# Moving two of three row-number look-ups out of relational attention, into the dense pass and edge attention

**Profiler page.** The page is one execution under the profiler, slowest core; times in us unless marked ns, Lnnn a source line. Parts: engine busy times, 40 slices in busy tenths (PEclk is TensorE's granted clock), DMA queues, the critical chain, the costliest instruction groups (busy, mean ns, idle before and its releaser), DMA issues. The chain is left out here.

```text
span 7899.4 us, 87971 instructions
## 1 busy us (share of the span) xinstructions
PE 5216.6 (66%) x21252; PEld 3487.6 (44%) x21252; DVE 5417.5 (69%) x13262; ACT 2082.5 (26%) x3444; POOL 3979.5 (50%) x3679
## 2 busy tenths in 40 slices
PE   4666489958888888888535588787788653351111
PEld 1333255536666666666423344444555443251100
DVE  9888668858888888888778744444788734533333
ACT  0111156634444444444200122222111110120000
POOL 0555334445444444444134444343555576677777
PEclk9888799966666767676566799899889865555555
DMA  1111168821111111110134444444444368873333
GB/s 8 36 37 37 56 249 296 295 87 20 22 21 21 22 21 22 20 23 19 16 108 143 130 139 143 128 140 130 138 141 145 120 203 209 204 206 98 82 82 72
DMA packets 516557, 807.59 MB, mean 102 GB/s; under 512 B 201132, under 2 KB 211404, under 8 KB 516303
## 3 DMA queue, kind: packets, MB, share of 16 engines
q1 hardware_dynamic: 375309, 592.17, 24.0%
q0 software_dynamic: 112896, 162.60, 9.9%
q10 hardware_dynamic: 28224, 51.39, 1.7%
HBM read 525.15 MB, written 287.21 MB: 103 GB/s over the span
## 5 line engine op out<-in xcount | busy, mean ns | idle before, releaser
L2344 PE MATMUL l_ps_h<-l_wcross,l_g 128*128 128x128 f32 x1568 | 569.8, 452 | 63.5 <-ACT l_g L2459 63.5
L2344 PEld LDWEIGHTS l_ps_h<-l_wcross,l_g 128*128 128x128 f32 x1568 | 443.8, 328 | 135.4 <-ACT l_g L2459 76.5
L1804 PE MATMUL l3d_ps_src<-l3d_ident,l3d_src_tile 128*128 128x128 f32 x196 | 53.3, 427 | 648.4 <-DMA l3d_src_tile<-edge_tab,rows_at_sum_s 629.9
L1706 DVE SCALAR_TENSOR_TENSOR l_msg<-l_ps_m,l_eb,l_kind 64x512 f32<-64x512 f32 x147 | 109.0, 742 | 535.5 <-PE l_ps_m L1599 525.2
L2333 PE MATMUL l_ps_y<-l_src_T,l_wrel 128*128 128x512 f32 x392 | 351.3, 994 | 140.0 <-ACT l_parts_p L2416 140.0
L2345 PEld LDWEIGHTS l_ps_a<-att,l_g 128*128 128x128 f32 x1568 | 441.2, 329 | 0.0
L152 POOL DMA_INDIRECT l_found_src_d<-node_rows,l_look_index_src_d x196 | 185.5, 947 | 506.1 <-DMA l_look_index_dst_s<-f_dst_s 460.6
L152 POOL DMA_INDIRECT l_src_tile<-t_x,rows_at_last_r x196 | 218.3, 1114 | 438.9 <-POOLq L70 221.4
L436 POOL DMA_INDIRECT by_dst<-sort_recst,sort_pos x196 | 193.7, 988 | 482.6 <-DVE sort_pos L354 445.8
L2345 PE MATMUL l_ps_a<-att,l_g 128*128 128x8 f32 x1568 | 400.7, 328 | 0.0
L406 PE MATMUL sort_ps_look<-sort_place,sort_loT 128*128 128x391 f32 x784 | 354.1, 584 | 60.2 <-DVE sort_looked L344 60.1
(11 more groups left out here) (423 smaller groups left out, 16501.1 us busy)
## 6 DMA issues: line engine op xcount, KB each, us to landing
t_x<-dense_x SPq DMA_DIRECT2D x147, 512.0 KB, 3.5
t_h<-dense_h SPq DMA_DIRECT2D x98, 512.0 KB, 4.0
sort_keys_of<-in_dst_src SPq DMA_DIRECT2D x98, 256.0 KB, 3.0
dense_x<-in_x SPq DMA_DIRECT2D x49, 512.0 KB, 5.4
out<-dense_x SPq DMA_DIRECT2D x49, 512.0 KB, 2.7
l_dst_tile<-t_x SPq DMA_DIRECT2D x98, 256.0 KB
l_dst_run<-f_run_r SPq DMA_DIRECT2D x98, 256.0 KB, 3.3
l_dst_run<-f_run_d SPq DMA_DIRECT2D x98, 256.0 KB, 3.4
```

Of the source, the lines that this page charges most:

```text
L1706: dve.scalar_tensor_tensor(out=msg[:], in0=ps_m[0:64, :], scalar=eb2[:, 0:1], in1=kind[:], op0=ALU.add, op1=ALU.mult).then_inc(s["msg"], 1)
L1804: ins = pe.transpose(slot(ps, u), tile[:, u, :], ident[:])
L2344: pe.matmul(ps_h[:, u * C:(u + 1) * C], slot(g[r % 2], u), wcross[:], start=True, stop=True)
```

**Old kernel.**

| What | Value |
|---|---|
| Median of 3 runs | 7890.2 us (7888.12 to 7900.89) |
| Profiled execution: its time, and its span | 7901.17 us, 7899.4 us |
| Busy share of the span: PE, DVE, POOL, ACT | 66%, 69%, 50%, 26% |
| Dense pass, start and first TensorE work on nodes | 961.33 us, 995.96 us |
| Relational attention: step in the middle (2500 to 2600) | 44.4 us |
| Last DVE work of relational attention ends; next phase's first DVE work | 3908.46 us, 3915.19 us |
| Edge attention: first gather, last DVE work ends | 4012.57 us, 4477.69 us |
| Edge attention: step in the middle | 9.27 us |
| Store of `weight_s` (98.0 KB in 6,272 pieces of 16 bytes), issue to landing | 17.2 us |

**Computes.**

```python
x = _layernorm(x + _L0_gnn_ref(x, edge_index, edge_type_4, ...))  # relational attention, 4 relations, 8 heads
x = _layernorm(x + _L1_gnn_ref(x, edge_index, W2, W3))            # attn = sum(x3[src] * x[dst]); out = segment_sum(attn * x2[src], dst)
x = _layernorm(x + _L2_gnn_ref(x, ..., src, dst, edge_type_2))    # 3 layers of perceptrons on edges and nodes
x = _layernorm(x + _L3_gnn_ref(x, edge_index, hyperedge_weight, ...))  # two hypergraph convolutions
```

**Patch.** Relational attention keeps only the look-up by destination in the order by source. The look-up by source in the order by destination goes into the dense pass: four indirect DMAs per step, two behind each of the first two GpSimd operations, and at the end of that phase the integers are made, and `last_r` (the same numbers in reversed order) by two pairs of matmuls with the flip matrix instead of one matmul and 196 copies of one column. The look-up by source in the order by source goes into edge attention, four indirect DMAs behind each fetch from the second on. Both now load all indices at once, in one DMA of 16-byte pieces ahead of the first step, and GpSimd waits for it before its first work.

```diff
+class LookUp:
+    def __init__(self, ph, name, table, flat):
+        self.table, self.flat = table, flat
+        self.index = ph.sb(f"{name}_index", [P, NC, U], I32)
+        self.found = ph.sb(f"{name}_found", [P, NC, U, 4])
...
+    def load_index(self, sp):
+        sp.dma_start(self.index[:], self.flat.rearrange("(c p u) -> p c u", p=P, u=U)).then_inc(self.s_index, 16)
+
+    def indices_in(self, pool):
+        gate(pool, self.s_index, 16, self.s_passed)
+
+    def fetch(self, pool, first, count):
+
+        for t in range(first, min(first + count, NT)):
+            c, u = divmod(t, U)
+            gather(pool, self.found[:, c], self.table, self.index[:, c, :], u, self.s_found)
...
@@ dense_pass @@
             for dst, src in loads:
                 sp.dma_start(dst, src).then_inc(s["weights"], 16)
+            seen.load_index(sp)
...
                     pool.tensor_tensor(x2[b][:], x1[b % 2][:], each_node(r1[b % 2]), ALU.mult).then_inc(s["x2"], 1)
+                    seen.fetch(pool, 4 * k, 2)
...
                     pool.tensor_tensor(u4[b][:], x3[b][:], each_row(b2c), ALU.add).then_inc(s["u4"], 1)
+                    seen.fetch(pool, 4 * k + 2, 2)
...
             pool.wait_ge(s["ready"], 3)
-            rounds(pool, body)
+            seen.indices_in(pool)
+            for i in range(PAIRS + LAST):
+                body(i, i % B4)
...
             rounds(pe, body)
+            pe.wait_ge(s["last_at"], 1)
+            for b, width in enumerate((P, NC * U - P)):
+                ins = pe.matmul(ps_u[0:width, b * CH:b * CH + P], last_at[:, b * P:b * P + width], flip[:], start=True, stop=True)
+            ins.then_inc(s["turned_ps"], 1)
+            pe.wait_ge(s["turned_at"], 1)
+            rest = NC * U - P
+            pe.matmul(ps_rows[:, 0:rest], turned_at[0:rest, 1, :], flip[0:rest, P - rest:P], start=True, stop=True)
+            pe.matmul(ps_rows[:, CH:CH + P], turned_at[:, 0, :], flip[:], start=True, stop=True).then_inc(s["over_ps"], 1)
...
             rounds(dve, body)
+            found = seen.all_found(dve)
+            dve.tensor_copy(last_at[:].rearrange("p (c u) -> p c u", u=U), found[:, :, :, 0]).then_inc(s["last_at"], 1)
+            for q, n in enumerate(("last_d", "first_d", "src_last_d")):
+                ins = dve.tensor_copy(rows_at[n][:], found[:, :, :, q])
+            ins.then_inc(s["rows_at"], 1)
...
@@ written_pool_steps, used by edge_attention with look_up=seen @@
+    if look_up:
+        look_up.indices_in(pool)
     for i in range(NC + behind):
         if i < NC:
             stream.fetch(pool, i, s_passed)
+            if look_up and i:
+                look_up.fetch(pool, (i - 1) * U, U)
...
+    if look_up:
+        look_up.fetch(pool, (NC - 1) * U, U)
...
@@ edge_attention @@
             sp.dma_start(w23[:], w["l1_w23"]).then_inc(s["weights"], 16)
+            seen.load_index(sp)
...
             skewed(dve, front, body)
+            dve.tensor_copy(rows_at["last_of_s"][:], seen.all_found(dve)[:, :, :, 0]).then_inc(s["rows_at"], 1)
...
@@ relational_attention @@
-        look_index = {n: ph.sb(f"look_index_{n}", [P, U], I32) for n in ("src_d", "src_s", "dst_s")}
+        look_index = {n: ph.sb(f"look_index_{n}", [P, U], I32) for n in ("dst_s",)}
...
-                for n, kind, field in (("last_d", "src_d", 0), ("first_d", "src_d", 1), ("src_last_d", "src_d", 2),
-                                   ("last_of_s", "src_s", 0), ("sum_s", "dst_s", 0), ("hw", "dst_s", 3)):
+                for n, kind, field in (("sum_s", "dst_s", 0), ("hw", "dst_s", 3)):
...
-            for n in ("last_d", "first_d", "src_last_d", "last_of_s"):
-                dve.tensor_copy(whole(ati[n]), whole(at[n]))
...
-            dve.wait_ge(s["turned_back"], 1)
-            for c in range(NC):
-                for u in range(U):
-                    ins = dve.tensor_copy(ati["last_r"][:, c, u:u + 1], ps_x[:, (NC - 1 - c) * U + U - 1 - u:(NC - 1 - c) * U + U - u])
-            ins.then_inc(s["indices"], 1)
```

More of the change, by code:

```diff
@@ L656, in normalize, with all_found, dense_pass @@
         ins.then_inc(done, 1)
-def dense_pass(nc, w, tab):
+class LookUp:
[3 more added lines that the diff above has]
+        self.found = ph.sb(f"{name}_found", [P, NC, U, 4])
+        self.s_index, self.s_found, self.s_passed = (ph.sem(f"{name}_{x}") for x in ("index", "found", "passed"))
+    def load_index(self, sp):
[6 more added lines that the diff above has]
+            gather(pool, self.found[:, c], self.table, self.index[:, c, :], u, self.s_found)
+    def all_found(self, eng):
+        eng.wait_ge(self.s_found, 16 * NT)
+        return self.found
+def dense_pass(nc, w, tab, node_rows, looked_up, rows_at):
     V = 2 * U
@@ L704, in dense_pass @@
         ps_h = [ph.ps(f"ps_h{b}") for b in range(2)]
+        seen = LookUp(ph, "seen", node_rows, looked_up)
+        turned_at = ph.sb("turned_at", [P, 2, P])
+        last_at = ph.sb("last_at", [P, NC * U])
+        flip = ph.sb("flip", [P, P])
         s = {n: ph.sem(n) for n in (
-            "weights", "ready", "row3", "w2T_ps", "w2T", "fold_ps", "fold",
+            "last_at", "turned_ps", "turned_at", "over_ps", "rows_at", "weights", "ready", "row3", "w2T_ps", "w2T", "fold_ps", "fold",
             "xT_ps", "xT", "u_ps", "sq0", "ss0", "root0", "r0", "rr", "v1", "x1", "root1", "r1", "x2", "x2T_ps", "x2T",
@@ L754, in by_tile @@
             return t[:].rearrange("p (v c) -> p v c", v=V)
-        loads = [(ident[:], w["ident"]), (wself[:], w["W_self"]), (b2col[:], w["nb2"]),
+        loads = [(ident[:], w["ident"]), (flip[:], w["flip"]), (wself[:], w["W_self"]), (b2col[:], w["nb2"]),
                  (raw["lang"][:], w["bias_lang"].rearrange("(a c) -> a c", a=1)), (raw["up"][:], w["nb2_rows"][2:3, :]),
@@ L1087, in _ @@
             rounds(dve, body)
+            found = seen.all_found(dve)
[3 more added lines that the diff above has]
+            ins.then_inc(s["rows_at"], 1)
+            dve.wait_ge(s["turned_ps"], 1)
+            rest = NC * U - P
+            dve.tensor_copy(turned_at[:, 0, :], ps_u[:, 0:P])
+            dve.tensor_copy(turned_at[0:rest, 1, :], ps_u[0:rest, CH:CH + P]).then_inc(s["turned_at"], 1)
+            dve.wait_ge(s["over_ps"], 1)
+            reversed_at = rows_at["last_r"][:].rearrange("p c u -> p (c u)")
+            dve.tensor_copy(reversed_at[:, 0:rest], ps_rows[:, 0:rest])
+            dve.tensor_copy(reversed_at[:, rest:NC * U], ps_rows[:, CH:CH + P]).then_inc(s["rows_at"], 1)
+            dve.wait_ge(s["rows_at"], 2)
 class Stream:
@@ L1355, in paired_sp_steps, with written_pool_steps @@
         indices(i, (i % 2, i // 2))
-def written_pool_steps(pool, stream, puts, s_passed, behind=2):
+def written_pool_steps(pool, stream, puts, s_passed, behind=2, look_up=None):
+    if look_up:
+        look_up.indices_in(pool)
     for i in range(NC + behind):
@@ L1365, in written_pool_steps, with edge_attention @@
                 p.put(pool, i - behind, ((i - behind) % 2, (i - behind) // 2), s_passed)
+    if look_up:
+        look_up.fetch(pool, (NC - 1) * U, U)
     for p in puts:
         pool.wait_ge(p.s_put, 16 * U * NC)
-def edge_attention(nc, w, tab, flat, kept, rows_at):
+def edge_attention(nc, w, tab, flat, kept, rows_at, node_rows):
     with Phase(nc, "l1") as ph:
@@ L1390, in edge_attention @@
         norm = Norm(ph, "norm", eps)
-        s = {n: ph.sem(n) for n in ("weights", "ready", "run", "prod", "att", "msg", "agg", "carry", "both", "out",
+        seen = LookUp(ph, "seen", node_rows, flat["src_s"])
+        s = {n: ph.sem(n) for n in ("rows_at", "weights", "ready", "run", "prod", "att", "msg", "agg", "carry", "both", "out",
                                     "passed", "sp_passed")}
@@ L1408, in _ @@
         def _(pool):
-            written_pool_steps(pool, src, (), s["passed"])
+            written_pool_steps(pool, src, (), s["passed"], look_up=seen)
         @block.tensor
@@ L1487, in _ @@
             skewed(dve, front, body)
+            dve.tensor_copy(rows_at["last_of_s"][:], seen.all_found(dve)[:, :, :, 0]).then_inc(s["rows_at"], 1)
+            dve.wait_ge(s["rows_at"], 1)
 def edge_perceptrons(nc, l, w, tab, flat, kept, rows_at):
@@ L2219, in relational_attention @@
             ph.ps(n) for n in ("ps_x", "ps_l", "ps_a", "ps_y", "ps_p", "ps_c", "ps_q", "ps_h"))
-        look_index = {n: ph.sb(f"look_index_{n}", [P, U], I32) for n in ("src_d", "src_s", "dst_s")}
-        found = {n: ph.sb(f"found_{n}", [P, U, 4]) for n in ("src_d", "src_s", "dst_s")}
-        at = {n: ph.sb(f"at_{n}", [P, NC, U]) for n in ("last_d", "first_d", "src_last_d", "last_of_s", "sum_s", "hw")}
+        look_index = {n: ph.sb(f"look_index_{n}", [P, U], I32) for n in ("dst_s",)}
+        found = {n: ph.sb(f"found_{n}", [P, U, 4]) for n in ("dst_s",)}
+        at = {n: ph.sb(f"at_{n}", [P, NC, U]) for n in ("sum_s", "hw")}
         ati = rows_at
-        flip = ph.sb("flip", [P, P])
         gap = ph.sb("gap", [P, NC * U])
```

(23 more changed lines are left out.)

**Estimate beforehand.** The prediction took what GpSimd has left in each phase as the bound: 7890 - 14 (relational attention) + 87 (edge attention) + 9 (dense pass) = 7972 us, range 7935 to 8010.

**After the run.** Slower: a run takes 1.6% more time than it did.

The changed kernel took 8017.4 us (median of 4 runs, 8012.36 to 8020.9) against 7889.16 us before (4 runs, 7884.71 to 7900.89): a ratio of 1.016, 95% interval 1.0142 to 1.0177. It is slower by 128 us where +82 us was forecast, and lies 7 us above the upper end of the forecast range, 8010 us.

What follows compares the result with a forecast made beforehand.

Steps and rivals of the forecast that it cites:

- Dense pass, forecast +9 us: Dense pass: 5.0 us more a step barely fits half-busy GpSimd; 5 us slipped steps, 3 index load, 1 end.
- Edge attention, forecast +87 us: Edge attention: GpSimd sets the step, 9.27 growing to 10.5 to 11 us, some 70 us; index load about 17 us.
- Relational attention, forecast -14 us: Relational attention: four small DVE copies fewer per step shorten the path, about 14 us over 49 steps.
- The end of relational attention: End of relational attention: removing 12.88 us of single-column copies hardly gains, as the weight_s store (17.2 us) lands behind them.
- The way to end on the other side: Relational attention: GpSimd's descriptor writing holds up DVE, fewer gathers shorten its step by over 2 us, about 7870; faster 0.04.

**Why the prediction was right in direction and wrong in size.**

The main cause of the measured 128 us is in the dense pass: +90 us of the 115 that the traces show. The look-ups there delay x4, a multiply of GpSimd of 1.9 us, until it lies over rr, a tiny multiply of VectorE with both inputs in SBUF. VectorE cannot finish rr before x4 ends: in the middle of the phase rr takes 1779 ns in the mean for 167, and x1, a large multiply of VectorE, stands behind it. Over all 49 steps rr took 81.2 us for 8.2 before, 73 of the 90 us. Another 5 us are x3, the VectorE multiply that lies partly under GpSimd's x2 (82.4 us for 77.4). The rest goes with TensorE: VectorE's wait for it ahead of u3, the add that takes TensorE's result, rose from 87.9 to 101.5 us, at a granted clock of 0.92 where it was 1.00 from 1100 to 1600 us (2.4 GHz all through; now it stands at 1.2 GHz for part of the time, as from 1334 us on, after TensorE had stood idle for 2.26 us where it had waited for 1.06 us at that place before). That is a consequence: with the second pair of look-ups issued behind x4 the clock was 1.00 again, the dense phase took 697.7 us for 696.1 before, and the kernel 7927.46 us. Edge attention adds 41 us, relational attention gives back 7.

Point by point:

- **Dense pass, forecast +9 us, measured +90: the step that failed.** I asked whether the four look-ups of a step fit into GpSimd's idle time (6.15 us idle, 5.0 wanted) and took a yes for the answer. They do fit, though they take some 5.5 us with their gaps: with two of them moved behind x4, GpSimd is 86% busy and the step stays at 12.33 us. What I left out is where they push the other GpSimd work. No compute engine waits for x4 by semaphore until a step later, only its store to memory does, so its delay looked free; but VectorE could not work on rr beside it. The profile had the sign of this in the groups of before: x3, a multiply with both operands in SBUF, took 1604 ns while its neighbours with an operand in PSUM took 1225, because it begins while GpSimd's x2 multiply still runs (in a step of the changed kernel where it began just behind x2 it took 1.22 us). The Trainium skill names such a lock in "SBUF — State Buffer", section "Who interferes with whom": VectorE and GpSimd share a pair of SBUF ports under an exclusive lock, taken by VectorE instructions with two SBUF inputs (against a GpSimd instruction that reads SBUF) and by copies, casts and tensor_scalars in a two-port mode, but not by tensor_reduce on this chip. The traces agree where they show such a pair: rr (two inputs in SBUF) was held for 1779 ns, a tensor_scalar from SBUF put in its place for 1882 ns, and a tensor_reduce of 1.20 us inside GpSimd's add kept its length. x1, with its large operand in PSUM, took 1223 ns beside x4, unharmed. No run here puts a copy or a cast under x4.
- **The cause by itself.** Making x4 late in the kernel before, with no look-up moved, cost 38 us (7931.94 us against 7894.35 for the kernel before beside it; 32 us in the dense phase). I had expected 75 to 90, but x4 then came 0.02 us behind rr and held v = rr * ss0, the next tiny multiply, 0.57 us longer instead. Swapping rr behind x1 in the changed kernel gave 37 us back. The size depends on which instruction meets x4 and for how long.
- **Edge attention, forecast +87 us, measured +41: the mechanism was right, two sizes were off.** GpSimd does set the step now: the wait for TensorE, 3.8 us a step before, is gone. But I added the look-ups to the gathers' old length, 1.12 us and gaps, 5.45 a step; in the longer step each gather takes 0.945 us at a pitch of 1.25, so the step is 10.0 us and not 10.5 to 11. (10.0 - 9.27) x 48 is 35 us. And I sized the load of all indices, for which GpSimd waits ahead of its first gather, by a store of 16-byte pieces, 17.2 us; the load landed in 5.8 us, and the first gather came 7.6 us later behind the start of the phase than before. With this look-up put back into relational attention, edge attention was 35 us shorter and the kernel took 7991.27 us; the other 6 of its 41 us stayed, and why is open.
- **Relational attention, forecast -14 us, measured -7: the term came from the wrong place.** Four small copies of VectorE fewer per step gave nothing, as the first and last start of an instruction that comes once in a step show, before and then after:

```profile
L2641 DVE TENSOR_REDUCE l_outc<-l_mixed x49: 4472/4574/4582, 1778.7 to 3885.0; 128x512 f32<-128x2560 f32 x49
```

```profile
L2703 DVE TENSOR_REDUCE l_outc<-l_mixed x49: 4472/4571/4579, 1861.8 to 3967.8; 128x512 f32<-128x2560 f32 x49
```

  48 steps took 2106.3 and 2106.0 us. VectorE reaches the instruction behind them that needs ScalarE's result earlier and waits there, which before it did only 3 times in the phase, for 0.9 us in all (a wait of VectorE after, 2200 to 3900 us: total, times, longest):

```profile
DVE l_lk L2585 <- ACT l_lg L2474: 12.0, 38, 0.3
```

  The 8 us that were won lie ahead of the first step, where VectorE waited for twelve look-ups and now for four (38.76 and 28.75 us); 1.6 us were lost at the end.
- **The end of relational attention: right.** Removing 12.88 us of single-column copies gained nothing, as said: the store of `weight_s`, issued 1.1 us behind VectorE's last instruction, still has to land, 18.8 us later (17.2 before); VectorE idles for 21.69 us there.
- **The way to end on the other side did not come.** I had named one: that relational attention's step would shorten by over 2 us. Twelve look-ups a step down to four left it unchanged, so GpSimd's gathers did not hold it up.

**What to carry to other kernels.**

Work given to an engine with idle time also shifts that engine's other work; ask for each shifted GpSimd instruction which VectorE instruction it will now lie over, and whether that one is of a kind that was held here (a multiply with both inputs in SBUF, or a tensor_scalar from SBUF to SBUF). A tiny VectorE instruction whose time grows by a GpSimd instruction's length (167 to 1779 ns) is the sign, and issuing the new work behind the old one can be nearly the whole repair in that phase (786.2 to 697.7 us here, where it was 696.1; the kernel went from 8017.4 to 7927.46 us, still slower than 7889.16 by the edge part). Where an engine comes to set a step, count its instructions at their undisturbed pitch, and before counting an instruction removed as time won, look for the wait that stands right behind it.

**What the runs showed of the hardware that I had not expected.**

- Of VectorE's instructions of eight columns from SBUF, both the two-operand multiply and the one-operand tensor_scalar were held by GpSimd's 1.9 us multiply (1779 and 1882 ns in the mean); reciprocals of the same size kept their 186 to 205 ns in every kernel, also where they lay inside a GpSimd multiply, as the one ahead of x3 does (0.18 us at 1328.14 us in the changed kernel, x2 from 1327.21 to 1329.11).
- A start of 0.02 us ahead of GpSimd's multiply was enough for rr to pass; with a start 0.26 us ahead of it, but under a gather that ended 0.03 us before the multiply, rr was held for its full length. What kept it in those 0.26 us was not settled. A held instruction does not always get in between two of GpSimd's: in one step of the run with the pair behind x4, rr began 0.37 us behind GpSimd's add and was held through the add and the multiply behind it, 3.87 us.
- The same 98 KB in 16-byte pieces took 17.2 us to store to memory and 5.8 us to load.
- Gathers in edge attention got shorter in the mean when their number doubled: 1122 ns before, 945 ns after. The median is 946 and 945; before, two of the four in a step took some 1.16 and 1.46 us. Why they no longer do was not looked into.
